# Audio block on eight cores: routing weights ahead of the exponential, and scaled expert weights written by ScalarE

### What does this kernel compute?

```python
h = tok(x)                     # gate of each pair of tokens: 64 x 187 x 192
h = h + attn(layernorm(h))     # 12 heads, log_int_softmax
h = h + ffn(layernorm(h))

def log_int_softmax(x, scale, bits=4):
    x_int = x / scale - max(x / scale)
    x0_int = floor(-0.6931 / scale)
    x_int = maximum(x_int, 30 * x0_int)
    q = floor(x_int / x0_int); r = x_int - x0_int * q
    exp_int = maximum(floor((r * (r + b_int) + c_int) * exp2(30 - q)), 0)
    ratio = round(sum(exp_int) / maximum(exp_int, 1))
    big = floor(log2(ratio)) (+1 if the rest is at least a half)
    return exp2(-clip(big, 0, 15)), or 0

def ffn(x):                    # E, K = 16, 4
    t = x * rsqrt(mean(x*x) + EPS) * scale
    g = t @ gate_w.T + gate_b
    w = softmax(top_k(g, K)) / K, scattered to (T, E)
    h = swiglu(einsum('th,ehf->tef', t, w1) + b1)
    y = einsum('tei,eih->teh', h, w2) + b2
    return x + einsum('teh,te->th', y, w) * K
```

### What was edited?

On VectorE `c_top` is placed ahead of the tile of step 14 and `c_weights` right behind it, ahead of the exponential and the sum of that step; the row maximum of step 16 is placed ahead of that step's tile. In SyncE's program the transposes of the patterns move from steps 3, 11 and 19 to steps 6, 13 and 22 once the experts run, and the load of an input from step 5 to step 9. ScalarE writes the scaled fp32 weights, and GpSimd only subtracts. GpSimd starts the preparation of the expert and projection weights after VectorE has split block 0.

```diff
--- before.py
+++ after.py
@@ -69,6 +69,7 @@
 
 FFN_EARLY = 10
 TILE_LAG, Y_LAG = 2, 4
+TURN_STEPS = (6, 13, 22)
 
 
 def build(nc, a):
@@ -498,14 +499,14 @@
                     d, f = ffn_at(k, t)
                     if runs(d):
                         load_w(d, f)
-                    if t % 8 == 3:
+                    if t in TURN_STEPS if d >= 0 else t % 8 == 3:
                         for b, g in back_at(k, t):
                             turn(b, g)
                     if f == 2 * Y_LAG and runs(d - 1):
                         store(d - 1)
+                    if t == 9 and runs(k + 2):
+                        load_x(k + 2)
                     if t == 5:
-                        if runs(k + 2):
-                            load_x(k + 2)
                         if k == 0:
                             load(ld_ffn, [(b2[:], a["b2"]), (w2[:, :, :], a["w2"])])
                     for c in chunk_jobs(k, t - 2):
@@ -855,6 +856,10 @@
                         S.activation(w1h0[:, cs], stage[c % 2][:, 0, 0:n], ACT.Copy, scale=lsw[:, 0:1])
                         S.activation(w1hR[:, cs], stage[c % 2][:, 1, 0:n], ACT.Copy, scale=lsw[:, 1:2]
                                      ).then_inc(w_high.sem, 1)
+                        sc.wait_ge(w_high.sem, c + 1)
+                        main, rest = stage[c % 2][:, 0, 0:n], stage[c % 2][0:64, 1, 0:n]
+                        S.activation(main, main, ACT.Copy, scale=lsw[:, 0:1])
+                        S.activation(rest, rest, ACT.Copy, scale=lsw[0:64, 1:2]).then_inc(w_scaled.sem, 1)
 
             for sig, dst, src in (
                     (ld_scal, scal[:], a["scal"].to_broadcast([128, 4])), (ld_scal, rec[:], a["sw_all"]),
@@ -942,16 +947,14 @@
                         pool.wait_ge(*a_dve.at(k, A_XN))
                         G.tensor_tensor(rstd[:, 0:3], vare[:, 0:3], negh[:, 0:3], ALU.pow).then_inc(a_rstd.sem, 1)
                         if k == -1:
+                            pool.wait_ge(*a_split.at(0, 1))
                             expert_weights()
                             projection_weights()
                     for c in chunk_jobs(k, t - 1):
                         first, n = CHUNKS[c]
                         cs = slice(first, first + n)
-                        pool.wait_ge(w_high.sem, c + 1)
+                        pool.wait_ge(w_scaled.sem, c + 1)
                         main, rest = stage[c % 2][:, 0, 0:n], stage[c % 2][0:64, 1, 0:n]
-                        G.tensor_scalar(main, main, lsw[:, 0:1], 1.0, ALU.mult, ALU.mult)
-                        G.tensor_scalar(rest, rest, lsw[0:64, 1:2], 1.0, ALU.mult, ALU.mult).then_inc(w_scaled.sem, 1)
-                        pool.wait_ge(w_scaled.sem, c + 1)
                         G.tensor_tensor(w1l0[:, cs], main, w1h0[:, cs], ALU.subtract)
                         G.tensor_tensor(w1l5[0:64, cs], rest, w1hR[0:64, cs], ALU.subtract).then_inc(w_ready.sem, 1)
                     if t == 10 and runs(k - 1):
@@ -1278,24 +1281,27 @@
                     d, f = ffn_at(k, t)
                     if f == Y_LAG and runs(d - 1):
                         block_out(d - 1)
+                    if t == 14 and runs(k - 1):
+                        c_top(k - 1)
+                    if t == 16:
+                        for b, g in front_at(k, t):
+                            softmax_max(b, g)
                     d, f = ffn_at(k, t - TILE_LAG)
                     if runs(d):
                         tile(d, f)
+                    if t == 14 and runs(k - 1):
+                        c_weights(k - 1)
                     if t == 5 and runs(k + 1):
                         stage_a_pool(k + 1, (par + 1) % 2, (par + 1) % 2)
                     if t == 8 and runs(k + 1):
                         stage_a_split(k + 1, (par + 1) % 2)
                     if t == 9 and runs(k):
                         values(k, par)
-                    if t == 14 and runs(k - 1):
-                        c_top(k - 1)
                     for part, when, at in ((softmax_max, 0, front_at), (softmax_power, 2, back_at),
                                            (softmax_quotient, 4, front_at), (softmax_exp, 6, front_at)):
-                        if t % 8 == when:
+                        if t % 8 == when and t != 16:
                             for b, g in at(k, t):
                                 part(b, g)
-                    if t == 14 and runs(k - 1):
-                        c_weights(k - 1)
                     if t % 8 == 6:
                         for b, g in front_at(k, t):
                             softmax_sum(b, g)
```

### What does the profiler show before the change?

One profiled execution on the slowest core, in us unless ns is written; L12 is line 12 of the kernel. 1 busy time (PEld: TensorE's weight loads), 2 busy tenths in 40 slices (PEclk: granted clock), 3 DMA queues, 4 the chain that ended last, 5 costly groups with the idle time before them and its releaser, 6 DMA issues.

```text
span 566.6 us, 7413 instructions; the slowest of 8 cores (559.7 to 566.6 us)
## 1 busy us (share of the span) xinstructions
PE 394.2 (70%) x2340; PEld 255.9 (45%) x2340; DVE 430.7 (76%) x657; ACT 347.3 (61%) x752; POOL 179.1 (32%) x193
## 2 busy tenths in 40 slices
PE   1437233237421678799668899884889999799996
PEld 0213111013210345466445566553556766567775
DVE  6641998989998958988998799799978864654442
ACT  1038574747544678697658888984676655355552
POOL 1080484777593730305250203073120400400000
PEclk9996555556555699999889999998898999899999
DMA  5520445050602033232020242513034352045310
GB/s 130 106 86 2 114 161 142 0 154 1 186 8 42 1 87 69 85 83 58 15 69 2 86 105 71 122 34 69 1 86 92 84 112 69 2 96 146 75 42 21
DMA packets 52722, 41.26 MB, mean 73 GB/s; under 512 B 33802, under 2 KB 50122, under 8 KB 52554
## 3 DMA queue, kind: packets, MB, share of 16 engines
q1 hardware_dynamic: 51628, 40.54, 29.0%
q10 hardware_dynamic: 1056, 0.26, 0.3%
HBM read 32.42 MB, written 1.28 MB: 59 GB/s over the span
## 4 chain that ended last, share of the span: by engine, by line
DVE 39%; PE 31%; ACT 10%; DMA 7%; issue 7%; POOL 3%; SPq 1%; ACTq 0%; DVEq 0%; POOLq 0%
PE bank L625 15%; PE bank L654 9%; DVE q L1014 5%; DVE ee L1142 4%; DVE rsum L1150 4%; DVE rmax L1116 3%; DVE pat L1170 3%; ACT ee L817 3%; DMA lring<-w_rows 2%; POOL ee L936 2%; ACT ai L803 2%; DVE th L1014 2%; DVE pat L1173 2%; DVE uring L1261 2%; DVE pat L1014 1%
## 5 line engine op out<-in xcount | busy, mean ns | idle before, releaser
L654 PE MATMUL bank<-w,uring 128*128 128x192 f32 x576 | 111.0, 331 | 0.0
L625 PE MATMUL bank<-tT,w1h 128*128 128x384 f16 x384 | 98.3, 339 | 8.7 <-ACT uring L705 6.9
L654 PEld LDWEIGHTS bank<-w,uring 128*128 128x128 f32 x576 | 98.3, 194 | 7.4 <-issue 1.7
L625 PE MATMUL bank<-tT,w1l 128*128 128x384 f16 x384 | 97.0, 336 | 0.0
L936 POOL TENSOR_SCALAR ee<-ee,rs 128x187 f32<-128x187 f32 x96 | 48.7, 527 | 137.3 <-DVE rs L1154 137.3
L1265 DVE SCALAR_TENSOR_TENSOR uring<-lring,uring 128x384 f32<-128x384 f32 x96 | 55.0, 573 | 24.3 <-ACT lring L792 16.7
L705 ACT ACTIVATE uring<-bank 128x384 f32<-128x384 f32 x96 | 46.5, 484 | 40.5 <-PE bank L625 40.4
L625 PE MATMUL bank<-tT,w1hR 128*128 128x384 f16 x192 | 64.6, 336 | 0.0
L790 ACT ACTIVATE lring<-bank 128x384 f32<-128x384 f32 x96 | 46.9, 489 | 28.8 <-PE bank L625 22.6
L803 ACT ACTIVATE ai<-sint,nmax 128x187 f16<-128x187 int8 x144 | 51.6, 438 | 8.6 <-DVE nmax L1014 8.6
L792 ACT ACTIVATE lring<-lring 128x384 f32<-128x384 f32 x96 | 50.2, 523 | 3.0
(11 more groups left out here) (172 smaller groups left out, 746.6 us busy)
## 6 DMA issues: line engine op xcount, KB each, us to landing
lring<-w_rows SPq DMA_DIRECT2D x96, 96.0 KB, 3.1
wring<-w_rows SPq DMA_DIRECT2D x96, 96.0 KB, 3.0
lring<-in_w SPq DMA_DIRECT2D x4, 768.0 KB, 5.5
uring<-in_w SPq DMA_DIRECT2D x4, 768.0 KB, 4.9
w<-in_w SPq DMA_DIRECT2D x1, 2304.0 KB, 10.4
x<-in_x SPq DMA_DIRECT2D x8, 192.0 KB
ee<-in_wqk SPq DMA_DIRECT2D x1, 960.0 KB, 7.5
out<-res SPq DMA_DIRECT2D x8, 96.0 KB
```

Of the source, the lines that this page charges most:

```text
L625: last = mm(ps[:, 0:COLS], w[:, col:col + 128], T[:, j, :], start=n == 0, stop=n == 4)
L654: last = mm(o, slot_cols(u[t3 % RING][:, :], s), w2[:, t3, :], start=False, stop=t3 == TILES - 1, skip_group_check=True)
```

### How long did it take before?

| | before |
|---|---|
| median of 3 runs | 569.83 us (569.69 to 571.58) |
| profiled execution, own time | 568.41 us |
| its span, slowest core | 566.6 us (cores 559.7 to 566.6) |
| PE busy | 394.2 us, 70% |
| DVE busy | 430.7 us, 76% |
| ACT busy | 347.3 us, 61% |
| POOL busy | 179.1 us, 32% |
| chain that ended last | DVE 39%, PE 31%, ACT 10%, DMA 7%, issue 7%, POOL 3% |

### Did it help?

The kernel now needs 2.8% less time.

The changed kernel takes 553.99 us (553.19 to 554.83, 4 runs) where the kernel before takes 570.61 us beside it; the ratio is 0.9715, 95% interval 0.9692 to 0.9738, so 16.3 us less, with 14.9 to 17.6 in the interval.

The account below looks back on a forecast made before the run. It took VectorE and TensorE to share the limit in the expert stretch and VectorE to be the limit before it. Savings of 8 + 1 + 2 = 11 us off 569.8 gave 559 us, range 551 to 568.

Parts of the forecast that it names:

- changes of block: Expert stretch, first three block changes: VectorE's waits for routing weights close, 11.3 us, of which 8 us reach the end.
- Early stretch: Before the experts, VectorE the limit (60.64 of 65.00 us): 5 us relieved against 3 us of ScalarE delay, 2 us net.
- ScalarE's delay: Before the experts: two added writes in each of eight big chunks, 14.7 us of ScalarE work, counted as 3 us delay.
- The last block: End of the expert stretch: no softmax beside it and its gate arrives late, so it saves at most 1 us.
- SyncE's order: SyncE's queue: later transposes let the weight loads go ahead of them, counted as 1 us.
- GpSimd's wait for the first split: Before the experts: frees about 3 us of normalisations, but delays bias rows, next input and its difference as much; counted 0.
- The slow case: About 577 us: half of ScalarE's 14.7 us on the scores-and-shifts chain, 3 us late input, transition savings swallowed; slower, chance 0.08.

### Why the prediction came near, and where its sum was wrong

The main cause of the measured gain of 16.3 us is that GpSimd no longer scales the expert weights beside VectorE's softmax. With the scaling moved to ScalarE alone, and nothing else of the change, the kernel took 559.65 us against 570.66, 11.2 us less by the ratio of 0.9804; with the scaling given back to GpSimd in the changed kernel it took 562.56 us instead of 553.99, 8.6 us more. In the trace the stretch before the experts went from 118.12 to 107.70 us, VectorE's busy time for the same 99 instructions from 108.44 to 96.72 us.

The prediction said 559 us, 551 to 568. The time fell into the range, but the two main terms of its sum of 11 us were wrong in opposite ways: it gave 2 us to the stretch before the experts, worth 8.6 to 11.2 us, and 8 us to the changes of block, worth 4.5 us by the medians. That the sum came near is in part luck.

- **Early stretch, mis-sized.** It said that VectorE is the limit before the experts begin, that GpSimd's work slows it, and that ScalarE has room. All three held. But it counted 5 us of relief less 3 us of delay by ScalarE, 2 us net. Measured: 11.7 us of VectorE's busy time relieved and no net delay by ScalarE that could be told from noise, 8.6 to 11.2 us in all. The relief was there to read in the trace before. VectorE's three fp16 scalings of 128x2244 elements, first where GpSimd was idle, then beside the four instructions of one chunk:

```profile
56.80 0.87 DVE L1014 TENSOR_SCALAR q<-ai,consts 128x2244 f16<-128x2244 f16 x1 [7.14 <-ACT ai L803]
57.70 0.81 DVE L1014 TENSOR_SCALAR xq<-q,consts 128x2244 f16<-128x2244 f16 x1
58.54 0.75 DVE L1014 TENSOR_SCALAR q<-q 128x2244 int16<-128x2244 f16 x1
...
87.23 1.44 DVE L1014 TENSOR_SCALAR q<-ai,consts 128x2244 f16<-128x2244 f16 x1
88.70 2.05 DVE L1014 TENSOR_SCALAR xq<-q,consts 128x2244 f16<-128x2244 f16 x1
90.79 2.06 DVE L1014 TENSOR_SCALAR q<-q 128x2244 int16<-128x2244 f16 x1
```

```profile
85.67 1.02 POOL L952 TENSOR_SCALAR uring<-uring,lsw 128x768 f32<-128x768 f32 x1 [3.03 <-ACT w1hR L856]
86.67 1.39 POOL L953 TENSOR_SCALAR uring<-uring,lsw 64x768 f32<-64x768 f32 x1
88.15 2.00 POOL L955 TENSOR_TENSOR w1l<-uring,w1h 128x768 f16<-128x768 f32 x1
90.12 2.13 POOL L956 TENSOR_TENSOR w1l<-uring,w1hR 64x768 f16<-64x768 f32 x1
```

That is 3.1 us in one group of the softmax.

- **Why the collisions cost so much.** The second, third and fourth of those GpSimd instructions ended at 88.06, 90.15 and 92.25 us, and VectorE's three scalings at 88.67, 90.75 and 92.85 us, each 0.60 or 0.61 us behind: most of the 0.75 to 0.87 us that each takes alone came after GpSimd was done. This is a full block and no sharing. The Trainium skill states such a rule in "SBUF — State Buffer", section "Who interferes with whom": between a VectorE instruction in a mode that uses two ports and a GpSimd instruction, the one that comes first holds the port pair that they share for its whole length, and the other waits. The trace agrees, with the 0.60 us above. The reduction of 128x2244 fp32 elements took 2.49 us each time in this stretch, before and after.
- **ScalarE's delay, 3 us counted, none found.** With the scaled write left out on both engines, ScalarE had 13.5 us less to do and the kernel took 555.56 us, 1.6 us more. The interval of that run (0.9698 to 0.9799) holds the changed kernel's 0.9715, so no more is shown than that the writes cost nothing that could be told from noise; 3 us less would lie outside it. What its trace shows is a reason for a small loss: ScalarE's write had delayed GpSimd's subtraction by 3 us, past two scalings of VectorE that otherwise take 2.13 and 2.06 us instead of 0.81 and 0.75, and VectorE's busy time rose by 4.3 us.
- **Changes of block, right in kind, too large by the medians.** It said that the waits for the routing weights would close, 11.3 us at VectorE, of which 8 reach the end. The waits at the first three changes did close. With VectorE's order put back alone the kernel took 558.49 us, so the order gives 4.5 us by the medians; the interval of that run leaves anything from nothing to 8.6 us. The step that failed is that the weights would leave 2.5 us earlier with the exponential behind them: the tanh between the two halves of the routing stands on ScalarE behind 2.17 us of squares, scores, a table load of 1.28 us and a GELU, and VectorE now waits 3.14 us for it at the first change. From the start of the routing to its end it took 6.5 us after and 6.7 us before at the first change; from the softmax's fp16 product ahead of it to its end, 11.2 us in both at the second, and 8.9 against 9.9 us at the third. By these figures what gained was mostly the row maximum (2.48 us) ahead of the tile, which fills the wait for memory; no run moves it without the routing, so this is not shown apart.
- **The last block, held.** It counted at most 1 us. The wait for the weights is 5.53 us after and 5.48 us before, and the wait for the gate ahead of it grew from 0.91 to 4.47 us. With VectorE's order put back alone both waits came to 9.4 us (7.02 and 2.36), against 10.0 us in the changed kernel and 6.4 us before, so the order isn't what lengthened them; what did is open.
- **SyncE's order, 1 us counted.** With the transposes and the input load at their old steps the kernel took 554.28 us, 0.3 us more: no effect that can be told from noise, although VectorE's waits for the weights from memory rose from 5.5 to 14.3 us in the trace.
- **GpSimd's wait for the first split, 0 counted, held.** It said that what VectorE gains in the normalisations is lost again by the later difference of the next input. Three normalisations fell from 4.45 to 0.96 us, that difference started at 45.60 us against 42.36, and the second row maximum at 73.94 us against 73.73. Without this wait the kernel took 553.02 us, 1.0 us less, within noise.
- **The slow case.** It gave 577 us for half of ScalarE's 14.7 us on the path and 3 us of late input on top. These are 10.4 us and give 580 us from 569.8; it is 577 only with the 3 us of the normalisations taken off again. Neither part came: the writes cost nothing that could be told from noise, and the late input took back what the normalisations gave and 0.2 us more.

The parts undone one by one in the changed kernel come to 8.6 + 4.5 + 0.3 - 1.0 = 12.4 us. The scaling alone and VectorE's order come to 11.2 + 4.5 = 15.7 us. The measured gain is 16.3 us. The runs' intervals reach 1.9 to 4.5 us to either side, so these sums don't contradict each other, and whether the parts help each other is left open.

### What carries over to other kernels?

Before a piece of work on GpSimd is counted as free because that engine is 30% busy, take the same VectorE instruction where GpSimd is idle and where it is not, and sum the differences over the stretch: here 11.7 of 108.4 us. When two halves of a chain on one engine are moved together, ask what the other engine does between them, as the instruction that stood there may only have hidden its time. And ask when a faster engine will release a third one: with ScalarE's writes left out, GpSimd's subtraction came 3 us earlier, into VectorE's scalings, and VectorE's busy time rose by 4.3 us.

### What did the runs show of the hardware?

- VectorE's fp16 scaling of 128x2244 elements took 0.75 to 0.87 us alone and 2.05 to 2.13 us when it started 0.1 to 0.7 us behind a GpSimd subtraction of 1.64 to 2.13 us. Behind a GpSimd scaling of 1.39 us it took 1.44 us. It ended 0.60 or 0.61 us behind GpSimd in all five cases, three with GpSimd scaling and two with the scaling left out.
- Moving 16 scaling instructions of 128x768 and 64x768 fp32 elements from GpSimd to ScalarE (0.94 and 0.92 us each) took 22.8 us off GpSimd's busy time in the stretch before the experts, cost ScalarE 14.0 us and relieved VectorE of 11.7 us.
- With GpSimd scaling, TensorE's granted clock in that stretch was 0.51 on one core and 0.75 on another, in two kernels, with the same length of 118.1 us.
